# First router by largest-eight and replace-first-match; 8-bit weights' rounding three to four heads later; last down weights loaded in four parts

**Profile.** How to read it: one execution, slowest core, us unless ns; L and a number is a source line. 1 busy time by engine, 2 the same in 40 slices (tenths; PEclk the granted TensorE clock), 3 DMA queues, 4 the chain that set the end, 5 groups by cost and what they waited for, 6 DMA issues and landing times.

```text
span 1004.5 us, 12940 instructions
## 1 busy us (share of the span) xinstructions
PE 821.2 (82%) x4202; PEld 521.0 (52%) x4202; DVE 679.0 (68%) x1125; ACT 405.2 (40%) x832; POOL 419.3 (42%) x313
## 2 busy tenths in 40 slices
PE   7968898743988888898389787999975897979993
PEld 3323333332767666676377534555543786546661
DVE  5889999797898888889756645677835546522222
ACT  5843323251444443443254632665540641113331
POOL 3036666012657656665349501414521152323331
PEclk9978887856999999999589997999997998979997
DMA  5121115280212212220200113122026001161114
GB/s 214 48 84 78 68 63 213 121 300 20 84 44 84 83 44 84 84 80 3 73 1 1 39 61 115 51 89 86 28 70 228 9 1 63 43 205 42 49 48 151
DMA packets 28099, 81.68 MB, mean 81 GB/s; under 512 B 3312, under 2 KB 17152, under 8 KB 26528
## 3 DMA queue, kind: packets, MB, share of 16 engines
q1 hardware_dynamic: 25648, 73.25, 21.1%
q0 software_dynamic: 2256, 6.18, 1.7%
q10 hardware_dynamic: 144, 1.57, 0.4%
HBM read 65.64 MB, written 17.35 MB: 83 GB/s over the span
## 4 chain that ended last, share of the span: by engine, by line
PE 41%; DVE 21%; issue 20%; POOL 9%; DMA 4%; ACT 3%; SPq 1%; DVEq 0%; POOLq 0%; ACTq 0%
PE ps L522 6%; POOL M L689 5%; PE ps L1347 5%; PE ps L1714 4%; PE ps L1718 4%; PE ps L513 3%; PE ps L1756 3%; PE ps L911 3%; PE ps L799 2%; POOL ZT L994 2%; PE ps L1366 2%; DVE M L658 2%; DVE M L666 1%; PE ps L1632 1%; PE ps L1364 1%
## 5 line engine op out<-in xcount | busy, mean ns | idle before, releaser
L799 PE MATMUL ps<-W,F 128*128 128x256 f32 x544 | 150.9, 402 | 45.0 <-DVE W L867 22.3
L799 PEld LDWEIGHTS ps<-W,F 128*128 128x128 f32 x544 | 101.7, 197 | 77.9 <-DVE W L867 42.1
L600 POOL TENSOR_TENSOR M<-M 128x1024 f32<-128x1024 f32 x32 | 75.3, 2353 | 86.1 <-DVE M L474 47.4
L696 POOL TENSOR_TENSOR W<-W,M 128x1024 f32<-128x1024 f32 x32 | 75.4, 2355 | 84.5 <-DVE M L666 84.5
L1785 ACT ACTIVATE N<-ps 128x512 f32<-128x512 f32 x128 | 69.5, 595 | 82.2 <-PE ps L1718 82.2
L831 ACT ACTIVATE F<-ps 128x128 f32<-128x128 f32 x136 | 37.7, 277 | 149.8 <-PE ps L799 149.8
L658 DVE TENSOR_TENSOR_SCAN M<-ps,M 128x512 f32<-128x512 f32 x64 | 78.0, 1219 | 21.4 <-POOL M L689 21.4
L1714 PE MATMUL ps<-M,W 32*128 32x256 f32 x512 | 75.4, 424 | 15.8 <-DVE W L1812 10.6
L1806 DVE TENSOR_REDUCE W<-ps 128x4 f32<-128x1024 f32 x64 | 78.1, 1221 | 9.9 <-PE ps L1718 6.8
L786 PE MATMUL ps<-W,F 128*128 128x256 f32 x272 | 83.2, 389 | 0.0
L522 PE MATMUL ps<-M,ident 128*128 128x512 f32 x128 | 74.6, 737 | 7.5 <-DVE M L625 7.5
(11 more groups left out here) (276 smaller groups left out, 1705.6 us busy)
## 6 DMA issues: line engine op xcount, KB each, us to landing
M<-dbl_scratch SPq DMA_DIRECT2D x48, 512.0 KB, 3.8
W<-in_gu SPq DMA_DIRECT2D x1, 4800.0 KB, 16.5
W<-in_gu SPq DMA_DIRECT2D x1, 4352.0 KB, 13.7
att_scratch<-W SPq DMA_DIRECT2D x32, 128.0 KB
slot_scratch<-in_slots SPq DMA_DIRECT2D x1, 3999.0 KB, 18.8
M<-slot_scratch SPq DMA_DIRECT2D x3, 1032.0 KB, 9.3
W<-in_gu SPq DMA_DIRECT2D x2, 1536.0 KB, 7.5
W<-in_dn SPq DMA_DIRECT2D x1, 2176.0 KB, 18.5
```

The source lines that it names most:

```text
L600: nc.gpsimd.tensor_tensor(dBu[:, t, :], du[0][:, t, :], Bb[:, par, :], ALU.mult).then_inc(S("dBu_rdy"), 1)
L696: nc.gpsimd.tensor_tensor(u[1][:, t, :], u[1][:, t, :], hC[:, t, :], ALU.add).then_inc(S("y1_acc"), 1)
L799: last = nc.tensor.matmul(up, ztt[:, par, c, :], gu[:, c, s, :], start=(c == 0), stop=(c == DC - 1))
```

**Old kernel.**

| What | Value |
|---|---|
| Time, median of 3 runs (range) | 1009.87 us (1009.80 to 1012.67) |
| The profiled execution's own time | 1006.27 us |
| Its span | 1004.5 us |
| Granted TensorE clock, mean | 0.891 of full speed |
| PE (TensorE matmul) busy | 821.2 us, 82% |
| DVE (VectorE) busy | 679.0 us, 68% |
| POOL (GpSimd) busy | 419.3 us, 42% |
| ACT (ScalarE) busy | 405.2 us, 40% |
| Load of the block-3 down weights (dn3a) | 2048 KB, 8.2 us from issue to landing |

**Reference program.**

```python
# block 0, feed-forward: 16 experts in 4 groups, 4 chosen from the 2 best groups
biased = sigmoid(x @ gate_weight.T) + expert_bias
top2, _ = top_k(biased.reshape(T, 4, 4), 2)
_, gidx = top_k(top2.sum(-1), 2)
masked = where(emask > 0, biased, -inf)        # emask: the two groups
_, sel = top_k(masked, 4)
w = take_along_axis(scores, sel, axis=1)
w = 2.5 * w / (w.sum(-1, keepdims=True) + 1e-20)
out = sum over experts e of w_e * (silu(x @ g_e.T) * (x @ u_e.T)) @ d_e.T
# block 2, cross-attention, 32 heads of 8; its output is @ Wout + bout
w = softmax(q @ k.T / sqrt(8)); attn = w @ v
# block 2, feed-forward: weights rounded to 8 bits
wq = w.astype(float8_e4m3fn).astype(float32); y = (x @ wq) * scale
# block 3, feed-forward: 16 experts, 2 chosen, with down weights w2 and sw2
```

**Change tried.** The ranking of the sixteen masked scores is replaced: for each of the eight token tiles one operation finds the eight largest of a row; the last four of these are overwritten with a number that does not occur; a second operation per tile replaces the first match of each remaining value by a mark; one comparison turns marks into the choice. The ranking of the four groups stays as it was. VectorE's operation on the 8-bit down weights moves from head 3 to head 7, GpSimd's six pieces that follow it from heads 6 to 11 to heads 9 to 14. The load of dn3a is cut in four, behind the stores of heads 2, 4, 6 and 8, and the load of dn3s goes behind that of head 10.

```diff
-LD_W3 = 7 * 16
+LD_W3 = 10 * 16
...
-                top_k(link, bi, NEXP, 4, sel)
+                best = rank[:, 0:8 * NT].rearrange("p (t k) -> p t k", t=NT)
+                for t in range(NT):
+                    last = nc.vector.max(best[:, t, :], t3(bi)[:, t, :])
+                link(last)
+                link(nc.vector.memset(best[:, :, 4:8], NEVER))
+                for t in range(NT):
+                    last = nc.vector.match_replace(t3(tmp1)[:, t, :], best[:, t, :], t3(bi)[:, t, :], TAKEN)
+                link(last)
+                link(nc.vector.tensor_scalar(sel, tmp1, TAKEN, None, ALU.is_equal))
...
-                    sp.dma_start(dn3a, a["dn3a"]).then_inc(S("ld_w3"), 16)
+                if 2 <= e < 10 and e % 2 == 0:
+                    part = slice((e - 2) // 2 * (NEXP // 4), e // 2 * (NEXP // 4))
+                    sp.dma_start(dn3a[:, part], a["dn3a"][:, part]).then_inc(S("ld_w3"), 16)
+                if e == 10:
                     sp.dma_start(dn3s, a["dn3s"]).then_inc(S("ld_w3"), 16)
...
-                if 6 <= e < 12:
-                    fp8_gpsimd(pool, e - 6)
+                if 9 <= e < 15:
+                    fp8_gpsimd(pool, e - 9)
...
-                if h == 3:
+                if h == 7:
                     fp8_vector(dve, 1)
```

More of the change, by code:

```diff
@@ L1110, in top_k @@
             link(nc.vector.tensor_scalar(into, rk, float(k), None, ALU.is_lt))
+        TAKEN, NEVER = 3.0e38, 2.5e38
         def router_vector(dve, link, r):
```

**Estimate beforehand.** It took a serial VectorE chain to bound the first router and VectorE's wait for scales to lie in the attention loop's path. 9 + 5 + 0.5 - 1 = 13.5 us less gave 996.4 us, between 992 and 1002.

**Effect.** Change in run time: -1.5%.

The kernel takes 996.24 us (median of 4 runs, 994.77 to 997.12) in place of 1011.27 us (4 runs, 1009.80 to 1013.09): a ratio of 0.9845 with a 95% interval of 0.9813 to 0.9876, or 15.0 us less by the medians. On a second chip the same two kernels took 995.92 against 1013.83 us, a ratio of 0.9847 (0.9807 to 0.9887). A ratio here is not the quotient of the two medians, which on the second chip would be 0.9823; where the two disagree, the text goes by the ratio and its interval.

A forecast was written before the change was run, and what follows sets the result against it.

The forecast's parts named there:

- the router: First router: replacing five VectorE passes and a comparison with searches and replacements gains 8.2 to 9.8 us, summed as 9.
- the wait: Attention, head 3: VectorE's 5.0 us standing for the scales of the down weights goes, as they have landed by head 7.
- slow clock behind it: Attention, behind the gap at head 3: perhaps 0.5 us of slow TensorE clock goes too.
- the moved operation: Attention, head 7: VectorE's operation stays, where TensorE has no idle time, and may cost up to 1 us.
- the two main terms: First router's serial VectorE chain shortened, 9 us; VectorE's wait for scales at head 3 removed, 5 us.
- 4.5 net: Attention: 5 us from the scales' wait plus 0.5 us of slow clock, less 1 us for VectorE's operation at head 7.
- estimate of 0.1 to 0.2 us for each search and replacement: First router: sixteen small operations, chained only at the end of each eight, 2 to 3.7 us in all.
- The forecast's way to a slower kernel: Searches and replacements over 1.2 us each, 20 us; moved rounding delays heads 9 to 14 over 5 us: 1014 us, chance 0.02.
- the load in parts: Load of the down weights cut in four: moves no wait that the forecast saw, no change.
- GpSimd's later pieces: Attention, heads 9 to 14: GpSimd's pieces have room there, no change.

**Why the prediction was right, and which terms were off.**

The forecast was 996.4 us, from 9 us for the router, 5 for the wait and 0.5 for slow clock behind it, less 1 for the moved operation. The time is 996.24 us, and 15.0 us of gain stand against 13.5 forecast: the time before, in the runs made beside the change, was 1.4 us higher than the one that the forecast started from. The mechanism of the two main terms was right; that the time came within 0.2 us is luck. The attention gained 6.5 us between the two profiles where 4.5 net were forecast, and this miss, together with the smaller ones, was made up by the higher time before.

**Main cause: the first router, 9.43 us.** Ranking the sixteen scores by comparing each with each was five passes over 128 x 2048 numbers on VectorE, while TensorE and GpSimd waited for the weights. It took 11.85 us; the search for the eight largest and the replacement of the first matches take 2.42. TensorE's idle time fell from 22.23 to 12.84 us, and with this part alone in the kernel before the time fell from 1014.75 to 1003.76 us (ratio 0.9892, 0.9865 to 0.9918). The forecast of 8.2 to 9.8 us held, and so did its estimate of 0.1 to 0.2 us for each search and replacement: eight searches took 0.71 us and eight replacements, each with an instruction that loads its values, 1.24 us. (It took the estimate from a small operation of 0.17 us "with its wait"; 0.17 us is the operation without the wait, and the next one starts 0.21 us after it.) On the duration of such passes the Trainium skill ("VectorE: DVE Perf Modes", the section on the TRN2 errata) gives (N + 151) / 0.96 ns for an addition of two fp32 tiles with N elements a partition, 2291 ns at 2048: the trace agrees with 2.29 us for each of the four passes that combine two tiles. By the same section every VectorE operation that reads on-chip memory (SBUF) pays a fixed extra time, so that many small tiles pay it each time. Here the searches, of 16 elements, show 161 ns each, but eight without a wait between them took 0.71 us together and not 1.29, so they overlap. The forecast's way to a slower kernel, over 1.2 us for each of the sixteen operations, did not happen; 20 us in place of 11.85 with nothing won in the attention would also have given about 1018 us, and not the 1014 it named.

**Second cause: VectorE's wait for the scales, about 6 us.** VectorE stood 5.0 us at head 3, waiting for a load that is issued only once head 0 is stored, and the whole loop over heads stood with it. Moved to head 7 the operation finds its data there. The head with the wait fell from 8.87 to 3.94 us, 4.93 less: that term was right. From the shifted query of head 1 to that of head 5 the operation at head 3 costs 6.0 to 6.4 us, between profiles whose clock was alike ahead of it. With this operation alone moved in the kernel before (to head 5) the time fell to 1008.29 from 1014.75 us (ratio 0.9931, 0.9909 to 0.9953, or 4.8 to 9.2 us). With it alone put back to head 3 in the kernel after, the time was 1000.89 against 995.92 us on one chip and 998.74 against 996.24 on two; these differences do not clear the noise.

**Mis-sized: the slow clock behind the wait.** The forecast gave it 0.5 us. In the kernel before, TensorE, idle for 4.87 us, came back at a granted clock of 0.61 in the head behind, and that head took 5.49 us in place of 3.94: 1.55 us. In the five profiles with the operation at head 3 that head took 5.29 to 5.67 us, at 0.59 to 0.68.

**Mis-sized: the operation at its new place.** The forecast took up to 1 us off, because TensorE has no idle time there. The measured cost is nil: the step from head to head is 3.94 us with it and without. What counted was not TensorE's idle time but VectorE's: it has 0.96 us ahead of the shifted query in the heads around, and the operation takes 0.95.

**No effect, as forecast: the load in parts.** Alone in the kernel before, it gives 1013.33 against 1014.75 us (ratio 1.0001, 0.9968 to 1.0033). GpSimd's later pieces were not run alone. With VectorE's operation moved by itself the attention's gain was already there, so they are not its cause, and with the operation at head 3 the attention took 138.9 us with the later pieces and the load in parts, 139.2 without. A small gain from them elsewhere is not excluded: with the new ranking, the later pieces and the load in parts the kernel took 998.74 us, with the new ranking alone 1003.76 us, at ratios whose intervals overlap.

The two parts alone gave 11.0 us (8.3 to 13.7) and 7.0 us (4.8 to 9.2) by their ratios, the whole change 15.7 and, on the second chip, 15.5 us: within these intervals the parts make up the whole.

**What to carry to other kernels.**

A ranking of few values that holds up all engines is worth replacing by the search for the eight largest: its price here was 0.09 us for each search and 0.155 us for each replacement, for a tile of 128 rows, with no wait between the eight of a kind. In a loop that several engines go round together, a wait of one engine for a load can be the whole loop's wait, as it was here, and TensorE's lower clock behind the gap comes on top (1.55 us here); a side operation can be free where it fits the idle time that its own engine has in each round. Before a difference between two single profiles is explained, it should be looked for in a third, since the stretch that stands out may be untouched code under another clock.

**What the runs showed of the hardware.**

TensorE's clock differs from execution to execution of the same instructions. In the step from head 1 to head 2 the granted clock was 1.00 (the level of 2.4 GHz) and the step 3.87 us in one profile of the changed kernel, 0.50 (1.2 GHz) and 6.01 us in another; in the step ahead of it both had TensorE busy for 4.40 of 4.92 us at 0.50. In the stretch ahead of the second router it was 0.86 in the profile of the kernel before and 0.64 in that with the load in parts; the 32 matmuls of the second router's logits took 5.05 us in the first and 7.01 in the second. What decides the level in one execution and not in another, these runs do not show. The kernel before ranged from 1003.4 to 1017.2 us over 17 runs on one chip, at mean granted clocks of 0.894 in the fastest and 0.882 to 0.884 in the two slowest of these. The Trainium skill ("TensorE: Matmul & The Clock Gate", section "What's actually happening") states that the number of matmuls at the lower clock, before the clock first rises, differs between runs of the same kernel; these traces show such a difference in the middle of a kernel, as in the step above.
